# Keys before queries, and new places in the issue order, in a fused attention and FFN block

## What was changed

Keys become front unit 3 and the queries units 4 to 7. In the first round SyncE, and no longer ScalarE, places the keys, ahead of the first queries. The key weights have a semaphore of their own, and their split goes ahead of the query weights. In round -1 the first half's maxima are sent ahead of the stacking of queries. The maxima of batch 0 have their own order (one unit of the second half ahead of the first half's transpose, where the other batches have four), rounds -2 and -1 have tables of their own for the front, and nearly all tables of the other rounds have new values. The tables of the last batch (LAST_...) stay.

```diff
-A_DELAY = 4
-A_ORDER = ([(0, u) for u in HALF_UNITS] + [(1, u) for u in HALF_UNITS[:A_DELAY]] + [(0, None)]
-           + [(1, u) for u in HALF_UNITS[A_DELAY:]] + [(1, None)])
+def max_order(delay):
+    return ([(0, u) for u in HALF_UNITS] + [(1, u) for u in HALF_UNITS[:delay]] + [(0, None)]
+            + [(1, u) for u in HALF_UNITS[delay:]] + [(1, None)])
+MAX_ORDER, FIRST_MAX_ORDER = max_order(4), max_order(1)
+KEYS_UNIT, QUERY_UNIT = 3, 4
+LATENT_UNIT = QUERY_UNIT + G
...
 MAX_AT = [
-    7, 7, 7, 9, 10, 10, 12, 13, 15, 16, 19, 21, 23, 23, 27, 27, 28, 29, 30, 32, 32, 34, 34, 35, 35, 36, 37, 38, 38,
-    40, 41, 42, 43, 44, 44, 46, 46, 49]
+    7, 8, 8, 9, 10, 10, 11, 13, 15, 16, 17, 17, 18, 20, 21, 22, 23, 25, 27, 28, 29, 29, 32, 34, 34, 36, 37, 38, 39,
+    39, 40, 43, 43, 44, 46, 46, 47, 50]
 FIRST_MAX_AT = [
-    5, 5, 7, 7, 7, 7, 9, 9, 9, 11, 11, 14, 14, 14, 18, 18, 18, 18, 18, 20, 20, 23, 23, 30, 30, 30, 32, 32, 38, 38,
-    38, 41, 42, 42, 45, 46, 47, 49]
-FRONT_AT = [1, 4, 12, 17, 19, 29, 32, 39, 42]
-PROJECT_AT = [23, 23, 25, 25]
-TAIL_AT = [34, 36]
-WEIGH_AT = [[5, 8, 14, 14], [21, 21, 21, 21], [31, 34, 34, 34], [40, 47, 47, 47]]
-ONES_AT = [19, 31, 40, 52]
+    6, 7, 7, 7, 7, 7, 14, 14, 14, 14, 15, 15, 15, 18, 18, 18, 21, 26, 29, 30, 31, 33, 35, 35, 35, 38, 38, 41, 41,
+    43, 44, 44, 44, 45, 46, 46, 46, 50]
+FRONT_AT = [1, 3, 12, 16, 19, 30, 32, 40, 42]
+PROJECT_AT = [22, 24, 25, 27]
+TAIL_AT = [36, 38]
+WEIGH_AT = [[8, 8, 14, 14], [21, 21, 21, 21], [32, 34, 34, 34], [41, 48, 48, 48]]
+ONES_AT = [21, 32, 41, 50]
...
-SCALE_AT = [22, 23, 24, 27]
-ADD_AT = [[13, 20, 20, 20, 20, 21], [29, 32, 32, 32, 32, 32], [38, 39, 44, 45, 45, 48], [48, 48, 49, 49, 54, 54]]
+SCALE_AT = [7, 17, 20, 21]
+ADD_AT = [[10, 12, 12, 14, 14, 18], [24, 25, 25, 26, 29, 30], [41, 41, 42, 42, 42, 42], [48, 48, 48, 49, 49, 49]]
...
+OPENING_FRONT_AT = [0, 3, 14, 15, 20, 29, 31, 35, 42]
+OPENING_FRONT_ACT_AT = [3, 20, 22, 26, 31, 33, 36, 37, 42]
+OPENING_NORM_AT = [11, 15, 21, 21]
+OPENING_FIRST_NORM_AT = [38, 38, 39, 43]
+OPENING_LOW_AT = [15, 18, 22, 29, 34, 41]
...
@@ sync
+            for copy in range(3):
+                sp.dma_start(wkv3[:, copy, :], wkv_down).then_inc(wkv_loaded, DMA)
             for dst, src in (
-                (wkv3[:, 0, :], wkv_down), (wkv3[:, 1, :], wkv_down), (wkv3[:, 2, :], wkv_down),
                 (wv_in[:], wv_up.rearrange("c h k -> c (h k)")),
...
+                if top and t < 0:
+                    place_max(0)
+                if is_first(t):
+                    sp.wait_ge(f_free, KEYS_UNIT + 1)
+                    place_keys(sp, par)
                 if prep:
                     stack_queries(0)
-                if top:
+                if attend and top:
                     place_max(0)
...
@@ scalar
-                if is_first(t):
-                    act.wait_ge(f_free, 8)
-                    place_keys(act, par)
...
@@ tensor
-                    elif u < 8:
-                        if u < 7:
-                            out = bank[:]
-                            high, low = (w[:, 2 * (u - 3):2 * (u - 2)].rearrange("p j e c -> p (j e c)")
+                    elif u < LATENT_UNIT:
+                        if u == KEYS_UNIT:
+                            out, high, low = bank[0:KS, :], wkv_high[:], wkv_low[:]
+                        else:
+                            out, g = bank[:], u - QUERY_UNIT
+                            high, low = (w[:, 2 * g:2 * (g + 1)].rearrange("p j e c -> p (j e c)")
...
@@ vector, split_keys and the round
-            dve.wait_ge(late_loaded, 5 * DMA)
+            dve.wait_ge(wkv_loaded, 3 * DMA)
...
-                    if is_first(t) and u == STATS_AT:
+                    if is_first(t) and u == stats_at:
+                        split_keys()
                         keep_queries()
-                    if is_first(t) and u == LOW_AT[1]:
-                        split_keys()
```

More of the change, by code:

```diff
@@ L65, with order_of, turn_of, last_of @@
 PAIR_UNITS = len(HALF_UNITS) // 2
-A_DELAY = 4
-A_ORDER = ([(0, u) for u in HALF_UNITS] + [(1, u) for u in HALF_UNITS[:A_DELAY]] + [(0, None)]
-           + [(1, u) for u in HALF_UNITS[A_DELAY:]] + [(1, None)])
-A_UNITS = len(A_ORDER)
-MAX_T = [A_ORDER.index((half, None)) for half in range(2)]
-LAST_OF_HALF = [max(v for v, (of, u) in enumerate(A_ORDER) if of == half and u) for half in range(2)]
+A_UNITS = 2 * len(HALF_UNITS) + 2
+def max_order(delay):
+    return ([(0, u) for u in HALF_UNITS] + [(1, u) for u in HALF_UNITS[:delay]] + [(0, None)]
+            + [(1, u) for u in HALF_UNITS[delay:]] + [(1, None)])
+MAX_ORDER, FIRST_MAX_ORDER = max_order(4), max_order(1)
+def order_of(b):
+    return FIRST_MAX_ORDER if b == 0 else MAX_ORDER
+def turn_of(b, half):
+    return order_of(b).index((half, None))
+def last_of(b, half):
+    return max(v for v, (of, unit) in enumerate(order_of(b)) if of == half and unit)
+KEYS_UNIT, QUERY_UNIT = 3, 4
+LATENT_UNIT = QUERY_UNIT + G
 T_UNITS = 3
@@ L116 @@
 assert all(a <= b for at in (MAX_AT, FIRST_MAX_AT) for a, b in zip(at, [*at[1:], MAX_AT[0] + SCORES]))
[L117 to L120, removed]
+MASK_AT = [23, 31, 36, 37]
+FRONT_ACT_AT = [2, 9, 14, 17, 21, 31, 33, 42, 43]
+NORM_AT = [8, 8, 8, 8]
+FIRST_NORM_AT = [32, 34, 40, 40]
 TAIL_NORM_AT = [32, 32, 32, 32]
-TAIL_ACT_AT = 35
-READ_AT = [19, 29, 36, 47]
-SUM_AT = 4
+TAIL_ACT_AT = 37
+READ_AT = [19, 30, 38, 50]
+SUM_AT = 3
 STATS_AT = 4
[L127 to L133, removed]
-SCALE_AT = [22, 23, 24, 27]
-ADD_AT = [[13, 20, 20, 20, 20, 21], [29, 32, 32, 32, 32, 32], [38, 39, 44, 45, 45, 48], [48, 48, 49, 49, 54, 54]]
[L137 to L141, removed]
+LOW_AT = [13, 17, 20, 31, 34, 41]
+TAIL_SUM_AT = 28
+TAIL_STATS_AT = 28
+OUT_AT = 39
+NEXT_STATS_AT = 21
+INVERT_AT = 6
+SPREAD_AT = [6, 11, 17, 18]
+SCALE_AT = [7, 17, 20, 21]
+ADD_AT = [[10, 12, 12, 14, 14, 18], [24, 25, 25, 26, 29, 30], [41, 41, 42, 42, 42, 42], [48, 48, 48, 49, 49, 49]]
+FIRST_RSTD_AT = 33
+RSTD_AT = 5
+TAIL_RSTD_AT = 34
+BIAS_AT = 2
+TAIL_BIAS_AT = 37
+OPENING_FRONT_AT = [0, 3, 14, 15, 20, 29, 31, 35, 42]
+OPENING_FRONT_ACT_AT = [3, 20, 22, 26, 31, 33, 36, 37, 42]
+OPENING_NORM_AT = [11, 15, 21, 21]
+OPENING_FIRST_NORM_AT = [38, 38, 39, 43]
+OPENING_SUM_AT = 6
+OPENING_STATS_AT = 6
+OPENING_LOW_AT = [15, 18, 22, 29, 34, 41]
+OPENING_NEXT_STATS_AT = 28
+OPENING_FIRST_RSTD_AT = 31
+OPENING_RSTD_AT = 24
+OPENING_BIAS_AT = 0
 PARTS = 2
@@ L347, in front_bank @@
             own = (score0, score1, y_bank, den_bank)
-            return own[u - 3] if is_first(t) and 3 <= u < 3 + G else aux
+            return own[u - QUERY_UNIT] if is_first(t) and QUERY_UNIT <= u < QUERY_UNIT + G else aux
         def rounds(eng, one_round):
@@ L394, in place_max @@
                 def place_max(half):
-                    wait_batch_alone(sp, a_free, t, 1 - half, A_UNITS, MAX_T[half] + 1)
+                    wait_batch_alone(sp, a_free, t, 1 - half, A_UNITS, turn_of(t + 1 - half, half) + 1)
                     dst = q_stack[(1 + half + par) % 2][KC:KM, half * PAIRS:(half + 1) * PAIRS]
@@ L418, in stack_queries @@
                 def stack_queries(half):
-                    wait_batch_alone(sp, f_free, t, 2, F_UNITS, 3 + 2 * (half + 1))
+                    wait_batch_alone(sp, f_free, t, 2, F_UNITS, QUERY_UNIT + 2 * (half + 1))
                     wait_batch_alone(sp, s_full, t, 0, SCORES, SCORES // 2 * (half + 1))
@@ L553, in one_round @@
                         first_rstd(2)
-                    if t + 3 < B and u == FIRST_RSTD_AT:
+                    if t + 3 < B and u == first_rstd_at:
                         first_rstd(3)
@@ L566, in one_round @@
                                     add_probs(off, g, ADDED[turn // PARTS], turn % PARTS)
-                    if prep and u == RSTD_AT:
+                    if prep and u == rstd_at:
                         wait_batch(pool, f_normed, t, 1, 2, 2)
@@ L578, in one_round @@
                         pool.wait_ge(const_made, 6)
-                    if prep and u == (0 if is_first(t) else BIAS_AT):
+                    if prep and u == bias_at:
                         wait_batch(pool, f_free, t, 1, F_UNITS, 2)
@@ L585, in one_round @@
                         select_rows()
-                    if is_first(t) and u == RSTD_AT:
+                    if is_first(t) and u == rstd_at:
                         place_masks()
@@ L623, in one_round @@
                 attend, top, prep, end = stages(t)
+                front_act_at = OPENING_FRONT_ACT_AT if t < 0 else FRONT_ACT_AT
+                norm_at = OPENING_NORM_AT if t < 0 else NORM_AT
+                first_norm_at = OPENING_FIRST_NORM_AT if t < 0 else FIRST_NORM_AT
                 def exp(u):
@@ L685, in front_copy @@
                         nc.scalar.activation(x_high[:], front_bank(t, n)[:], ACT.Copy).then_inc(xh_made, 1)
-                    elif 3 <= n < 3 + G:
-                        for stacked in q_stacked[(n - 3) // 2]:
+                    elif QUERY_UNIT <= n < QUERY_UNIT + G:
```

(61 more changed lines are left out.)

15 lines of the change are left out of this document (9 added, 6 removed).

## The computation

```python
# x: (16, 512, 128) float32; H, HD, LD = 16, 64, 32
def attn(x, Wq, Wkv_down, Wk_up, Wv_up, Wout):
    q = einsum('bld,dhk->blhk', x, Wq)
    latent = einsum('bld,dc->blc', x, Wkv_down)
    k = einsum('blc,chk->blhk', latent, Wk_up)
    v = einsum('blc,chk->blhk', latent, Wv_up)
    s = einsum('bqhd,bkhd->bhqk', q, k) / sqrt(64)
    p = softmax(where(causal_mask, s, finfo.min), axis=-1)
    return einsum('bqhd,hdo->bqo', einsum('bhqk,bkhd->bqhd', p, v), Wout)
def ffn(x, kernel, bias, a, b):          # kernel quantised to int4 levels, plus a rank-16 term
    return x @ quantize_int4(kernel) + bias + (x @ a) @ b
x = x + 0.5 * ffn(layernorm(x), ...)
x = x + attn(layernorm(x), ...)
x = x + 0.5 * ffn(layernorm(x), ...)
```

## The kernel as it stood

| | before |
|---|---|
| device time, median of 3 | 811.04 us |
| profiled execution, its own time | 811.98 us |
| its span | 810.2 us |
| TensorE (PE) busy | 776.1 us (96%) |
| VectorE (DVE) busy | 626.9 us (77%) |
| GpSimd (POOL) busy | 663.7 us (82%) |
| ScalarE (ACT) busy | 552.3 us (68%) |
| DMA | 81.00 MB, 40.4% of the engines' span on the main queue |

### Profiler output for the unedited kernel

How to read it: one execution, slowest core, us unless ns; L and a number is a source line. 1 busy time by engine, 2 the same in 40 slices (tenths; PEclk the granted TensorE clock), 3 DMA queues, 4 the chain that set the end, 5 groups by cost and what they waited for, 6 DMA issues and landing times. The chain is left out here.

```text
span 810.2 us, 21032 instructions
## 1 busy us (share of the span) xinstructions
PE 776.1 (96%) x7518; PEld 587.6 (73%) x7518; DVE 626.9 (77%) x1912; ACT 552.3 (68%) x1113; POOL 663.7 (82%) x694
## 2 busy tenths in 40 slices
PE   5678999999999999999999999999999999999996
PEld 4556677768777777768777777778777877867565
DVE  3589677887878877887877878787877888776774
ACT  5354776867767676876767776776767776766671
POOL 5502789989898999989898999989898998889622
PEclk9868999999999999999999999999999999999999
DMA  4356625253634526263544526263544515250000
GB/s 100 90 139 148 146 63 141 58 141 91 148 83 113 131 61 153 50 148 93 124 108 100 145 57 147 56 152 83 135 105 101 143 46 134 68 126 16 15 28 14
DMA packets 81127, 81.00 MB, mean 100 GB/s; under 512 B 16048, under 2 KB 68544, under 8 KB 81024
## 3 DMA queue, kind: packets, MB, share of 16 engines
q1 hardware_dynamic: 79232, 78.40, 40.4%
q10 hardware_dynamic: 1792, 1.26, 0.6%
HBM read 9.90 MB, written 8.39 MB: 23 GB/s over the span
## 5 line engine op out<-in xcount | busy, mean ns | idle before, releaser
L543 POOL TENSOR_TENSOR first_probs<-first_probs,later_probs 128x768 f32<-128x768 f32 x360 | 450.6, 1287 | 18.5 <-PE bank L814 15.4
L1087 DVE TENSOR_REDUCE strip_max<-bank 128x8 f32<-128x512 f32 (+1 forms) x384 | 250.1, 678 | 22.1 <-PE bank L855 21.4
L639 ACT ACTIVATE later_probs<-bank 128x512 f32<-128x512 f32 x384 | 218.1, 597 | 69.6 <-PE bank L797 38.9
L855 PE MATMUL bank<-keys,q_stack 118*128 118x512 f32 (+7 forms) x1024 | 217.2, 310 | 5.3 <-DVE strip_max L1087 2.1
L639 ACT ACTIVATE first_probs<-bank 128x384 f32<-128x384 f32 (+1 forms) x320 | 151.1, 509 | 88.2 <-PE bank L801 58.0
L855 PEld LDWEIGHTS bank<-keys,q_stack 118*128 118x128 f32 x1024 | 177.7, 194 | 19.0 <-DVE strip_max L1087 4.6
L801 PE MATMUL bank<-q_stack,keys 119*128 119x384 f32 (+1 forms) x448 | 180.1, 415 | 0.9 <-ACT first_probs L639 0.6
L1087 DVE TENSOR_REDUCE maxima<-bank 128x1 f32<-128x512 f32 (+1 forms) x192 | 129.5, 682 | 16.4 <-PE bank L855 16.3
L797 PE MATMUL bank<-q_stack,keys 119*128 119x256 f32 x512 | 113.4, 304 | 1.1 <-ACT later_probs L639 1.0
L801 PEld LDWEIGHTS bank<-q_stack,keys 119*128 119x128 f32 x448 | 81.6, 188 | 35.7 <-ACT later_probs L639 16.7
L814 PE MATMUL bank<-later_probs,lat 128*32 128x384 f32 (+2 forms) x1536 | 99.8, 383 | 0.0
(11 more groups left out here) (142 smaller groups left out, 865.0 us busy)
## 6 DMA issues: line engine op xcount, KB each, us to landing
q_stack<-q_high SPq DMA_DIRECT2D x256, 128.0 KB, 2.4
q_stack<-q_low SPq DMA_DIRECT2D x128, 128.0 KB, 2.4
out_dram<-x SPq DMA_DIRECT2D x32, 256.0 KB, 2.7
x_in<-in_L_attn_x_bld_dram SPq DMA_DIRECT2D x16, 256.0 KB, 3.2
x_back<-out_dram SPq DMA_DIRECT2D x16, 256.0 KB, 3.0
keys<-keys_staged SPq DMA_DIRECT2D x15, 192.0 KB, 2.8
keys<-keys_staged SPq DMA_DIRECT2D x30, 96.0 KB, 2.7
keys<-keys_staged SPq DMA_DIRECT2D x15, 144.0 KB, 2.6
```

What stands on the lines that cost most here:

```text
L543: nc.gpsimd.tensor_tensor(total, total, probs_of(g, j)[:, heads], ALU.add).then_inc(added, 1)
L639: nc.scalar.activation(out, score_bank(t, u)[:, 0:heads * cols].rearrange("p (e q) -> p e q", e=heads), ACT.Exp).then_inc(exp_done, 1)
L855: last = nc.tensor.matmul(bank[:, col:col + n], queries, strips((par + off) % 2, KC, SEEN[w]), start=True, stop=True)
L1087: nc.vector.tensor_reduce(out, bank[:].rearrange("q (b k) -> q b k", k=strip), AX.X, ALU.max).then_inc(a_free, 1)
```

## A guess before measuring

The prediction took TensorE as full from 170 us on, leaving gains only in the opening: 811.0 - 2.8 (earlier first maxima) - 1.5 (half maxima sent earlier) = 806.7 us, between 802 and 811.5.

## Measured

The kernel needs nearly the same time, 0.47% less.

The changed kernel takes 808.25 us (median of 6 runs, 805.04 to 809.44) against 811.21 us before (median of 6, 810.44 to 812.9). The ratio is 0.9953, with a 95% interval of 0.9937 to 0.9968: faster by about half a per cent. The forecast was 806.7 us, between 802 and 811.5.

What follows compares the result with a forecast made beforehand.

Steps and rivals of the forecast that it cites:

- The first maxima start 2.8 us earlier.: Opening: with the keys ahead of the queries, the first strip of maxima starts about 42.5 us, 2.8 before 45.32.
- The limit that the forecast set next: Opening, TensorE's own order: transposes end at 39.8, a 0.6 us copy and 2.08 us of FFN products reach about 42.5.
- The half maxima are sent earlier, for 1.5 us.: Opening: half maxima close and go out earlier, one second-half unit ahead of the transpose instead of four; 1.5 us added.
- The sum of the opening, 4.3 us.: Opening: the whole forecast gain, 2.8 us from earlier maxima plus 1.5 us from half maxima closed and sent earlier.
- New places can hardly bring much, a round is not visibly idle.: Steady rounds: TensorE has work in 129.94 of 130 us, rounds last about 45 us, so new places bring hardly anything.
- A new place makes TensorE wait in order, 0.6 us a round.: Steady rounds: waits for a reduction, exponential or GpSimd sum cost 8.4 us over 14 rounds, giving 815 us; slower chance 0.14.

## Afterwards

### Why the total was right and half of its reasons were not

**The main cause.** The kernel gets faster mainly because the new places shorten the steady rounds. With the old front order they save 0.53 us in each (45.81 to 45.28 us), the keys ahead of the queries cost 0.28 of that again (45.56), and over 14 rounds 3.44 us are left. The end of the last batch gives 1.0 us back. These 2.4 us are most of the 3.0 us between the medians (811.21 and 808.25). The opening makes the rest. In the profiled executions batch 1 starts 2.74 us earlier (111.43 instead of 114.17), but two executions of the same opening differed by 3.1 us there, and the medians leave 0.5 to 2.0 us for it. Without the new places the gain is nil: with the new opening and order but the old places of the steady rounds the kernel took 812.99 us beside 812.04 before. With the new places on the old order and nearly the old opening, it took 807.92 us beside 812.29, as fast as the whole change. The largest single part of the outcome is therefore the new places, 6.4 to 6.9 us, and they carry the 3 to 3.5 us that the new order costs in the steady rounds. That order wins less in the opening than it costs there.

**"The first maxima start 2.8 us earlier."** Right, and a little more: 41.80 instead of 45.32 us, 3.5. The keys no longer wait behind the queries and behind 5.22 us of transfers issued by ScalarE. The limit that the forecast set next, the FFN products until about 42.5 us, came earlier than it said, as they ran at the full clock (1.16 us instead of 2.08). With ScalarE placing the keys again, maxima started at 45.02 us and batch 1 at 114.43, and the kernel took 810.62 us.

**"The half maxima are sent earlier, for 1.5 us."** The mechanism was half right: they are sent at 61.01 instead of 69.81 us, mainly because SyncE no longer holds them behind the stacking of the next queries, and not because one unit instead of four stands ahead of their transpose. With four units and all tables of before they still went out at 62.24 us, and with one unit but SyncE's old order at 67.57; this last kernel started batch 1 at 114.55 and took 810.55 us. The two moves do not add as two terms of a sum: either one taken back loses the whole gain of the opening.

**The sum of the opening, 4.3 us.** Too large. The scores start 5.34 us earlier, but round 0 takes 43.68 instead of 41.08 us, a loss that the forecast had no term for. What counts is the start of batch 1: 2.74 us in the profiled executions, 0.5 to 2.0 by the medians. With all tables old but the moves in, round 0 took 41.10 us, so the loss comes with the tables, of which batch 0's moves four more maxima units past the start of the scores; about 1.0 us of it goes with TensorE's half clock at the start of that round.

**"New places can hardly bring much, a round is not visibly idle."** This step failed. TensorE showed 129.94 us of 130 busy, and the new places took 0.5 us out of each round at unchanged matmuls; the stretch after shows less busy time (129.53) and its rounds are shorter. Matmul busy time does not show the pace: of 130 us the traces show 130.00, 129.53, 129.94 and 128.94 busy for rounds of 45.28, 45.56, 45.81 and 46.03 us with the same matmuls. The Trainium skill, "Perfetto Trace Analysis", section "Tensor Engine Instruction (MATMUL, LD_WEIGHTS)", states that the end of a matmul in a profile is an estimate, from the instruction's size and a delay, and not an observation. The trace agrees in so far as its busy time and the pace do not go together.

The weight loads do show the pace, in two ways. Their own busy time in the same 130 us falls as the rounds get longer: 102.44, 101.47, 100.49 and 99.66 us. And the waits of weight loads that the view lists between 90 and 740 us add up to 103.4, 105.5, 113.3 and 115.4 us, in the order of the rounds. One of them, 0.26 us before the second FFN's transposes in each of 13 rounds of the kernel before, is gone in the changed kernel, and it grew by 0.22 us a round where the new order met the old places. It can be at most half of the 0.53 us, and four runs that moved it away made larger waits, so which of the many new places save how much stays open.

**"A new place makes TensorE wait in order, 0.6 us a round."** This was named as the way to a slower kernel. It is real as a mechanism: the keys ahead of the queries under the old places cost 0.22 us a round, and on top of that one entry moved by one place cost 0.54 us a round (46.03 to 46.57 us, 812.99 to 820.82 us in all). The change came with a full set of places in which it does not happen.

The total of 806.7 us was close to 808.25 by luck: an opening put at 4.3 us brought 0.5 to 2.7, and the steady rounds and the end, put at nothing, brought 2.4.

### What to carry to other kernels

A full engine in the busy table is no proof that its order costs nothing: measure the pace, from the same event in one round to that in the next, and look at the busy time and the small waits of the weight loads as well. When a change combines a move with a new set of places, run the four combinations; here the places alone gave the whole gain, and the move cost more in the steady rounds than it won in the opening. Places in such an order are coupled through shared banks, and here each of the four moves by hand traded a wait of a quarter or half of a microsecond for a larger one.

### What the runs showed that was not expected

A steady round repeats to 0.05 us over most batches (45.78 to 45.83 before, 45.27 to 45.31 with the old order and new places), while whole executions of one kernel differ by up to 4.4 us (805.04 to 809.44). A difference of 0.25 us a round is thus read safely from one trace, where the totals need many runs. By the traces this spread lies in the opening: executions of the same instructions started batch 1 as much as 3.1 us apart, of which 1.8 us stood already at the first transposes (12.91 and 14.66 us).

TensorE's clock fell in the opening, after stretches with gaps. Before, it was granted 0.96 between 34 and 36 us, where TensorE was busy 1.04 of 2 us, and 0.50 from 36 to 52, while from 46 us on TensorE was busy throughout; after, it was back at 1.00 by 42 us, and fell to 0.50 again between 48 and 50 and between 68 and 70 us. These are the two levels, 1.2 and 2.4 GHz. The rows are stretches of 2 us, first of before,

```profile
34.00:36.00 2.00, 1.04 (x12) 1.04 (x12) 0.78 (x2) 1.86 (x6) 0.00 (x0) 0.96 0.91 203
36.00:38.00 2.00, 1.48 (x27) 1.25 (x30) 0.42 (x1) 0.00 (x0) 0.00 (x0) 0.50 0.88 196
50.00:52.00 2.00, 2.00 (x8) 1.55 (x8) 2.00 (x4) 0.00 (x0) 0.00 (x0) 0.50 0.54 140
52.00:54.00 2.00, 1.66 (x9) 1.35 (x7) 1.37 (x3) 1.19 (x2) 0.00 (x0) 0.77 0.53 160
```

and of after.

```profile
38.00:40.00 2.00, 2.00 (x28) 1.35 (x20) 0.77 (x2) 0.00 (x0) 0.00 (x0) 0.50 0.49 109
40.00:42.00 2.00, 1.31 (x10) 1.11 (x10) 1.97 (x3) 0.60 (x1) 0.00 (x0) 0.88 0.91 205
42.00:44.00 2.00, 1.33 (x8) 0.86 (x6) 1.93 (x7) 0.00 (x0) 0.00 (x0) 1.00 0.92 209
```

The Trainium skill, "TensorE: Matmul & The Clock Gate", section "Part 1: The HAM clock gate (the "warmup" mystery)", lists two states of the gate, 1.2 and 2.4 GHz, and none between them in the gate's own trace events; the trace agrees, with values between them only in stretches where it changes. The clock is not what brings the first exponential forward: with the new opening, the old places and the second FFN's transposes one place later, it was granted 0.73 between 30 and 80 us, less than the 0.76 of the kernel before, the first transposes started at the same time (14.66 and 14.72 us), and the first exponential came at 69.67 instead of 73.09 us. What share it has in the 111.43 us of the changed kernel's batch 1, with 0.90 in that stretch, was not isolated.
